# Opening of the mixing stage: first residual, second normalisation and last row copies in another order

## The chip, the cores and the metric

The kernel runs on one NeuronCore of a Trainium2 chip. The metric is the device time of one execution in microseconds (us); a time given for a kernel is the median of its runs.

## The reference, cut to what matters

The program is one decoder block on x of shape (8 sequences, 512 positions, 256 features) in float32, with three sublayers in a row. What is computed around the change is the end of the second sublayer and the beginning of the third:

```
x = x + windowed_attention(layernorm(x))          # first sublayer, result x1
x = x + cross_attention(layernorm(x), context)    # second sublayer, result x2
x = x + ffn(layernorm(x))                         # third sublayer
# ffn(t), 4 heads of 64, 8 experts:
#   y = layer_norm(t + mha(t)) * g1 + be1         # mha over the 8 sequences at one position
#   z = layer_norm(y + moe(y)) * g2 + be2         # each row goes to the expert with the largest logit
```

The attention of the third sublayer mixes the eight rows that share a position, one from each sequence. In the kernel this part is the mixing stage; t is the normalised x2 and t + mha(t) is called mixed.

## The kernel before, in words

Three programs follow each other, each of them a block of five instruction streams (SP, which issues transfers; POOL; DVE; ACT; PE) that order their work by semaphores. A block ends, and the next begins, when all five streams have arrived at its end.

The **attention program** does the first two sublayers, one sequence at a time, and closes with sequence 8 (n = B in the code). Its DVE writes x2 of that sequence in two halves (`residual`, L766, counted by x2_ready). SP then prepares the first group of the next stage: group g is 64 positions of each of the 8 sequences, that is 512 rows, held in the tile x_in as four tiles of 128 rows, with 16 partitions for each sequence. For sequences 0 to 6 the rows come back from DRAM (L554). For the last sequence they are copied inside the chip from x1_of(B), which is the tile xn, by four small transfers, one for each row tile c (L558); they need only the first half of x2. All eleven transfers count on group_loaded. Then `store_x2(B)` (L501) waits for the second half and stores x2 of the last sequence to DRAM, and SP reaches the end of the block. ACT has nothing more to do after its last copies.

The **mixing program** takes the 8 groups, n = 0 to 7, as a software pipeline written out by hand. In iteration n it mixes group n, projects group n + 1 (its normalised rows transposed, then q and k), and, from n = 1 on, routes group n - 1 (residual, second normalisation, logits, choice of expert, slots). Before iteration 0 the group 0 is normalised and projected.

- DVE: `ln_statistics(m)` waits for the load of group m, takes statistics (L92) and moments (L95). `ln_apply(m)` waits for the root and writes the normalised rows to the tile m_xn (L109); for m > 0 it waits until m_xnb is written, since m_xn holds one group. `maxima` (L2146) takes the maxima of the scores of two row tiles, `normalise(n, c)` (L2153, L2156) divides the exponentials of row tile c, `take_output` (L2162) adds a bias to an output. In iteration 0 the order is maxima, normalise 0, normalise 1, `ln_statistics(1)`, `ln_apply(1)`, normalise 2, normalise 3, outputs.
- POOL: `ln_first(m)` is the root of the variance of group m (an addition, L101, and a power, L103, called rstd). `bias(n, h)` (L2069) writes half h of the first residual, m_xnb = m_xn + b_o. Its order is ln_first(0), ln_first(1), then iteration 0: bias(0, 0), bias(0, 1), ln_first(2).
- PE: in iteration n it does the scores of both pairs (L2454, L2459), the values of group n (L2434), the transposes of the probabilities of row tiles 0 and 1 (L2469), `features(n)` (L2419: it transposes m_xn of group n + 1), values of row tile 0 (L2481), the four steps of q and k of group n + 1 (L2426) with the rest of the mixing between them, and from n = 1 on the routing (L2492, L2504, L2513, L2522 to L2530). The banks of ps_d are handed round in a fixed order: in iteration 0 `features` takes the bank of v0 and then that of v1, so it also waits until ACT has copied these.
- ACT: exponentials (L2334), copies of the turned probabilities (`turn`, L2343), of the values (L2364), of the transposed features (L2348), and q and k with bias (L2353, L2359). In iteration 0 the order is exps 0, exps 1, turn 0, exps 2, values 0 and 1, turn 1, features, exps 3, and so on.
- SP: `load_x(m)` loads group m to x_in by eight transfers (L2007), when `ln_apply(m - 1)` has ended. Behind load_x(n + 2) in its queue stand the weights of expert n (L2018, L2020), load_rows(n) (L2012), and in iteration 0 ten stores of filler rows (L2041).

The **expert program** then walks 39 tiles of sorted rows through their experts.

Of the kernel before, what the change touches and what calls it, by code (L numbers as in the profile page):

```python
# [26 lines left out]
B, S, D = 8, 512, 256  # L27
KD = D // P
TILES = S // P
# [113 lines left out]
def attention_program(nc, t, mem, later_loads, x_in, group_loaded, x2_stored):  # L143
# [3 lines left out]
    with ctx:  # L147
# [100 lines left out]
        ln_done = signal("ln_done", TILES)  # L248
# [7 lines left out]
        xT_ready = signal("xT_ready", KD)  # L256
# [50 lines left out]
        x2_ready = cross_signal("x2_ready", 2)  # L307
# [96 lines left out]
        with nc.Block() as block:  # L404

            @block.sync
            def _(sp):
# [146 lines left out]
                    sp.dma_start(x_in[s * POS:(s + 1) * POS, :, :],  # L554
                                 t["x2_groups"][0, s].rearrange("(c i) d -> i c d", i=POS)).then_inc(group_loaded.sem, 16)
                sp.wait_ge(x2_ready.sem, x2_ready.count(B, 1))
                for c in range(TILES):
                    sp.dma_start(x_in[(B - 1) * POS:B * POS, c, :],  # L558
                                 x1_of(B)[c * POS:(c + 1) * POS, 0, :]).then_inc(group_loaded.sem, 16)
                store_x2(B)  # L560
# [370 lines left out]
            def _(act):  # L931
# [245 lines left out]
                    iteration(n)  # L1177
                iteration(B - 1, last=True)
                closing(B - 1, B)

            @block.tensor
            def _(pe):
# [550 lines left out]
POS = 16  # L1733
# [79 lines left out]
def mixing_program(nc, t, mem, consts, keep, ahead, x_in, group_loaded, x2_stored):  # L1813

    ctx = ExitStack()
    with ctx:
# [179 lines left out]
        def post_norm_parts(n):  # L1996

            return (slice(0, 2), slice(2, TILES)) if isinstance(n, int) and n == NGROUPS else (slice(0, TILES),)

        with nc.Block() as block:  # L2000
# [51 lines left out]
            @block.gpsimd  # L2052
            def _(pool):
                nc.gpsimd.memset(half[:, :], -0.5).then_inc(consts_set.sem, 1)
                nc.gpsimd.memset(eps[:, :], EPS).then_inc(consts_set.sem, 1)
                nc.gpsimd.memset(ones16[:, :], 1.0).then_inc(consts_set.sem, 1)
                nc.gpsimd.memset(rows[:, :, :, 2 * D:ROW], 0.0).then_inc(consts_set.sem, 1)
                nc.gpsimd.memset(filler[:, :], 0.0).then_inc(consts_set.sem, 1)
                pool.wait_ge(consts_set.sem, CONSTS_SET - 2)
                nc.gpsimd.memset(filler[:, 2 * D:2 * D + 1], NO_TOKEN).then_inc(consts_set.sem, 1)  # L2060
                nc.gpsimd.tensor_scalar(b_qs[:, :], b_q[:, :], M_SCALE, None, ALU.mult).then_inc(consts_set.sem, 1)
                nc.gpsimd.tensor_copy(token[:, :], token0[:, :]).then_inc(token_next.sem, 1)
                def ln_first(m):
                    layernorm_rstd(nc, pool, moments, veps, eps[:, :], half[:, :], rstd, ln_moments, ln_veps, ln_rstd, m)

                def bias(n, half_):
                    pool.wait_ge(ln_done.sem, ln_done.count(n, TILES))
                    own = slice(2 * half_, 2 * half_ + 2)
                    nc.gpsimd.tensor_tensor(xnb[:, own, :], xn[:, own, :], b_o[:, :].unsqueeze(1).broadcast_to([P, 2, D]),  # L2069
                                            ALU.add).then_inc(xnb_ready.sem, 1)  # L2070

                def post_norm_rstd(n, k, own):
                    pool.wait_ge(ln1_moments.sem, ln1_moments.count(n, own.stop))
                    nc.gpsimd.tensor_tensor(veps1[:, own], moments1[:, own, 1], eps[:, own], ALU.add).then_inc(ln1_veps.sem, 1)
                    pool.wait_ge(ln1_veps.sem, ln1_veps.count(n, k + 1))
                    nc.gpsimd.tensor_tensor(rstd1[:, own], veps1[:, own], half[:, own], ALU.pow).then_inc(ln1_rstd.sem, 1)

                def number_rows(n):
                    if n >= 3:
                        sent = rows_sent[(n - 1) % 2]  # L2080
                        wait_apart(pool, pool_passed, sent.sem, sent.count((n - 1) // 2, 0))
                    wait_apart(pool, pool_passed, token_next.sem, token_next.count(n, 0))
                    nc.gpsimd.tensor_copy(rows[:, (n - 1) % 2, :, 2 * D], token[:, :]).then_inc(token_written.sem, 1)
                    wait_apart(pool, pool_passed, token_written.sem, token_written.count(n, 1))
                    nc.gpsimd.tensor_scalar(token[:, :], token[:, :], float(TILES * POS), None,
                                            ALU.add).then_inc(token_next.sem, 1)

                def send_rows(n, tiles=range(TILES)):
                    loaded = rows_loaded[(n - 1) % 2]
                    wait_apart(pool, pool_passed, loaded.sem, loaded.count((n - 1) // 2, 16 * B))  # L2090
                    wait_apart(pool, pool_passed, y_ready.sem, y_ready.count(n, TILES))
                    wait_apart(pool, pool_passed, slot_ready.sem, slot_ready.count(n, 1))
                    for c in tiles:
                        nc.gpsimd.indirect_dma_start(
                            out=t["sorted"], out_offset=bass.IndirectOffsetOnAxis(ap=slot[:, (n - 1) % 2, c:c + 1], axis=0),
                            in_=rows[:, (n - 1) % 2, c, :], in_offset=None).then_inc(rows_sent[(n - 1) % 2].sem, 16)

                def iteration(n, work=True, more=True):
                    if work:
                        for h in range(2):  # L2100
                            if n > 0:
                                pool.wait_ge(mixed_ready.sem, mixed_ready.count(n, h + 1))
                            bias(n, h)
                    if n > 0:
                        for k, own in enumerate(post_norm_parts(n)):
                            post_norm_rstd(n, k, own)
                        number_rows(n)
                    if more:
                        ln_first(n + 2)

                ln_first(0)
                pool.wait_ge(consts_set.sem, CONSTS_SET)
                ln_first(1)
                iteration(0)
                iteration(1)
                for n in range(2, NGROUPS):
                    iteration(n, more=n < NGROUPS - 2)
                    if n < NGROUPS - 1:
                        pool.wait_ge(yT_ready.sem, yT_ready.count(n, 2))
                    send_rows(n - 1)  # L2120
                send_rows(NGROUPS - 1, (0, 1))
                iteration(NGROUPS, work=False, more=False)
                send_rows(NGROUPS - 1, (2, 3))
                send_rows(NGROUPS)
                for sent in rows_sent:
                    pool.wait_ge(sent.sem, sent.count(NGROUPS // 2, 0))

            @block.vector
            def _(dve):
                def ln_statistics(m):  # L2130
                    if isinstance(m, int) and m == 0:
                        dve.wait_ge(group_loaded.sem, 16 * (B - 1 + TILES))
                    else:
                        dve.wait_ge(x_loaded.sem, x_loaded.count(m, 16 * B))
                    layernorm_statistics(nc, dve, x_in, stats, moments, passed, ln_stats, ln_moments, m)
# [97 lines left out]
                def iteration(n, project=True, more=True):  # L2233
                    route = not (isinstance(n, int) and n == 0)
                    maxima(n, 0)
                    maxima(n, 1)
                    normalise(n, 0)
                    if route:
                        mix(n, 0)
                    normalise(n, 1)  # L2240
                    if route:
                        mix(n, 1)
                    if route:
                        post_norm_statistics(n, whole)
                    else:
                        ln_statistics(1)
                    if project:
                        dve.wait_ge(xnb_ready.sem, xnb_ready.count(n, 2))
                        ln_apply(n + 1)
                    if route:  # L2250
                        post_norm_scale(n, whole)
                    normalise(n, 2)
                    if route:
                        post_norm_apply(n, 0, whole)
                    normalise(n, 3)
                    take_output(n, 0)
                    take_output(n, 1)
                    if more:
                        ln_statistics(n + 2)
                    if route:  # L2260
                        choose(n)
                    take_output(n, 2)
                    if route:
                        slots(n)
                    take_output(n, 3)
# [50 lines left out]
                whole = slice(0, TILES)  # L2316
                ln_statistics(0)
                ln_apply(0)
                iteration(0)
                for n in range(1, NGROUPS - 2):  # L2320
                    iteration(n)
# [619 lines left out]
```

## Time and profile before

| | |
|---|---|
| median of 3 runs | 1242.06 us (1239.85 to 1243.87) |
| time of the profiled execution | 1238.38 us |
| its span | 1236.7 us |
| mean granted clock of TensorE | 0.992 of full speed |
| busy share of the span | PE 94%, DVE 62%, ACT 43%, POOL 38% |
| attention program | up to about 685 us |
| mixing program | about 686 to 941 us |
| expert program | from about 942 us |

The times in the rows further down are microseconds from the start of the span of that one execution. PE is TensorE's matmuls, PEld its weight loads, DVE VectorE, ACT ScalarE, POOL GpSimd, SPq and ACTq the queues of transfers that SP and ACT issue. L2419 is line 2419 of the kernel. A name such as m_xn<-x_in,m_moments,m_rstd is the tile written and the tiles read. The granted clock is the clock that the throttle granted to TensorE, as a share of 2.4 GHz; it has two levels, 0.50 and 1.00.

### The profile page before, as it was taken

To read this page: it belongs to the slowest core of one execution; us is meant where nothing else is said; L and a number is where in the kernel's file an instruction comes from. 1 tells how busy PE (TensorE), PEld (TensorE's weight loads), DVE (VectorE), ACT (ScalarE), POOL (GpSimd) and SP (SyncE) were. 2 spreads that over 40 slices of the span, in tenths; PEclk is the share of its full clock that TensorE was granted. 3 is DMA by queue.
4 is the path that set the end of the run, shared out by engine and by line. 5 is a ranking of instruction groups with operands and counts; after the bars stand their busy time and mean duration, and the time that the engine had idled before them with its cause. 6 is when DMAs were issued, how large, how long until landed. Compare 5 with 4: busy or idle time off the path is not lost. (4 is left out here: it accounts for less than half of the span.)

```text
span 1236.7 us, 27459 instructions
## 1 busy us (share of the span) xinstructions
PE 1160.2 (94%) x8858; PEld 786.5 (64%) x8867; DVE 761.7 (62%) x2126; ACT 529.7 (43%) x1123; POOL 466.0 (38%) x678
## 2 busy tenths in 40 slices
PE   8999999999999999999898799999999999999996
PEld 3546465464554645546444456666666999999996
DVE  4555667856667577675546357666673655565654
ACT  5445454544544454544442345544433333333330
POOL 3334335244252441524421122443352444444444
PEclk9999999999999999999999989999999999999998
DMA  7233324043241432323212164544445111111210
GB/s 219 74 97 105 105 76 132 18 117 108 72 116 38 117 108 67 83 58 89 70 26 70 38 194 117 187 167 156 137 154 197 50 50 54 53 50 55 57 43 9
DMA packets 114285, 115.42 MB, mean 93 GB/s; under 512 B 29868, under 2 KB 100271, under 8 KB 114096
## 3 DMA queue, kind: packets, MB, share of 16 engines
q1 hardware_dynamic: 108816, 100.53, 28.3%
q0 software_dynamic: 4432, 12.66, 2.7%
q10 hardware_dynamic: 976, 1.45, 0.4%
q8 instruction: 34, 0.56, 0.2%
q14 instruction: 27, 0.22, 0.1%
HBM read 53.60 MB, written 23.30 MB: 62 GB/s over the span
## 5 line engine op out<-in xcount | busy, mean ns | idle before, releaser
L960 ACT ACTIVATE probs<-ps_b 128x512 f32<-128x512 f32 (+2 forms) x352 | 174.5, 537 | 91.6 <-PE ps_b L1422 36.5
L583 POOL TENSOR_SCALAR_AFFINE_SELECT probs<-probs 128x512 f32<-128x512 f32 x128 | 81.8, 639 | 266.3 <-ACT probs L960 262.9
L2827 PE MATMUL ps_c<-keep_w,e_hT 128*128 x624 | 141.0, 379 | 0.0
L2827 PEld LDWEIGHTS ps_c<-keep_w,e_hT 128*128 128x128 f32 x624 | 115.7, 190 | 14.1
L702 DVE CUSTOM_DVE_ANT_0 ps_a<-ps_a,mask_qk 128x256 f32<-128x256 f32 x224 | 89.0, 451 | 18.8 <-PE ps_a L1246 18.7
L696 DVE TENSOR_REDUCE top<-ps_a 128x2 f32<-128x512 f32 (+1 forms) x112 | 74.2, 684 | 28.7 <-PE ps_a L1246 27.8
L2788 ACT ACTIVATE e_yT<-ps_d 128x256 f32<-128x256 f32 x39 | 14.9, 384 | 172.6 <-PE ps_d L2806 172.6
L1246 PE MATMUL ps_a<-k_rows,q_rows 96*128 96x256 bf16 (+1 forms) x512 | 84.5, 260 | 4.6 <-DVE top L702 2.7
L1801 ACT ACTIVATE e_w_now<-keep_w 128x1024 f32 x78 | 78.1, 1049 | 22.8 <-issue 22.8
L1277 PE MATMUL ps_b<-q_rows,k_rows 98*128 98x256 bf16 (+1 forms) x512 | 75.3, 260 | 0.2
L2816 PE MATMUL ps_a<-e_yT,e_w_now 128*128 128x128 f32 x640 | 74.8, 275 | 0.3 <-ACT e_yT L2788 0.3
L2816 PEld LDWEIGHTS ps_a<-e_yT,e_w_now 128*128 128x128 f32 x640 | 73.1, 192 | 0.5 <-ACT e_yT L2788 0.5
L2816 PE MATMUL ps_b<-e_yT,e_w_now 128*128 128x128 f32 x608 | 71.0, 275 | 0.0
L2816 PEld LDWEIGHTS ps_b<-e_yT,e_w_now 128*128 128x128 f32 x608 | 69.4, 192 | 0.0
L570 POOL TENSOR_TENSOR parts<-rest,parts 128x512 bf16<-128x512 f32 x32 | 37.9, 1187 | 82.3 <-ACT parts L950 82.3
L1246 PEld LDWEIGHTS ps_a<-k_rows,q_rows 96*128 96x128 bf16 x512 | 39.9, 98 | 45.5 <-DVE top L702 11.9
L2426 PE MATMUL ps_d<-e_w_now,m_w_qkv 128*128 128x512 f32 x128 | 64.7, 633 | 1.6 <-ACT e_w_now L2348 0.9
L1320 PE MATMUL ps_c<-probs,v_ones 128*32 128x256 f32 (+1 forms) x1024 | 64.4, 359 | 0.0
L2731 POOL DMA_INDIRECT out<-e_result,e_token x39 | 40.4, 1036 | 60.1 <-DVE e_result L2778 58.3
L1204 PE MATMUL ps_d<-xT,w_qkv 128*128 128x512 f32 x128 | 62.6, 607 | 0.2
L2764 DVE TENSOR_TENSOR e_summed<-ps_c,e_yb 128x256 f32<-128x256 f32 x39 | 16.6, 425 | 63.1 <-PE ps_c L2827 63.1
L586 POOL TENSOR_SCALAR_AFFINE_SELECT probs<-probs 128x256 f32<-128x256 f32 x128 | 55.3, 432 | 0.0
(247 smaller groups left out, 2420.0 us busy)
## 6 DMA issues: line engine op xcount, KB each, us to landing
q_rows<-parts SPq DMA_DIRECT2D x96, 128.0 KB, 2.4
k_rows<-parts SPq DMA_DIRECT2D x96, 128.0 KB, 2.4
q_rows<-q_parts SPq DMA_DIRECT2D x96, 128.0 KB, 2.4
e_row<-sorted_rows SPq DMA_DIRECT2D x38, 258.0 KB, 2.7
keep_w<-in_e_w SPq DMA_DIRECT2D x16, 512.0 KB
keep_w<-in_e_w SPq DMA_DIRECT2D x8, 1024.0 KB
x_in<-in_x SPq DMA_DIRECT2D x8, 512.0 KB, 4.3
x_res<-in_x SPq DMA_DIRECT2D x8, 512.0 KB, 4.9
```

Of the source, the lines that this page charges most:

```text
L583: nc.gpsimd.affine_select(own, own, [[0, TILES], [1, P]], ALU.is_ge, keep_zero, base=0, channel_multiplier=-1).then_inc(probs_cut.sem, 1)
L696: nc.vector.tensor_reduce(top[:, c, first:first + heads], ps.rearrange("p (h k) -> p h k", h=heads), AX.X, ALU.max).then_inc(max_free.sem, 1)
L702: best = nc.vector.tensor_tensor_reduce(scores, scores, mask_qk[:, 1, :], 1.0, LEAST, ALU.add, ALU.max, top[:, c, first + i:first + i + 1])
L960: nc.scalar.activation(probs[:, user % 2, lo:lo + width], ps_exp[:, f % 2, 0:width], ACT.Exp).then_inc(exp_done.sem, 1)
L1204: mm = nc.tensor.matmul(ps, w_qkv[:, k, col:col + P], xT[:, k, :], start=(k == 0), stop=(k == KD - 1), skip_group_check=True)
L1246: mm = nc.tensor.matmul(ps[:, i * width:(i + 1) * width], q_rows[0:SPLIT_ROWS, k, q0:q0 + P], k_rows[0:SPLIT_ROWS, k, q0 + P - width:q0 + ...
L1277: mm = nc.tensor.matmul(ps[:, 256 * i:256 * i + q1 - q0], k_rows[:, h, kt * P:(kt + 1) * P], q_rows[:, h, q0:q1], start=(kt == 2), stop=Tr ...
L1320: mm = nc.tensor.matmul(ps_out[32 * j:32 * j + 32, g % 2, q0:q1], lhsT, rhs, start=(kt == order[0]), stop=True, skip_group_check=True)
L1801: nc.scalar.activation(self.w1_now[:, s, k, :], keep["w1"][:, k, bass.ds(e * DF, DF)], ACT.Copy).then_inc(self.w1_ready.sem, 1)
L2426: mm = nc.tensor.matmul(ps, w_qkv[:, k, j * P:(j + 1) * P], xT[:, k, :], start=(k == 0), stop=(k == KD - 1))
L2816: mm = nc.tensor.matmul(ps_h[s][:, f // 4, (f % 4) * P:(f % 4 + 1) * P], w1_now[:, s, k, f * P:(f + 1) * P], yT[:, s, k * P:(k + 1) * P], ...
L2827: mm = nc.tensor.matmul(ps_out[:, s, 0:D], hT[:, s, f, :], w2[:, bass.ds(e * KF * D + f * D, D)], start=(f == 0), stop=(f == KF - 1))
```

## The change

```diff
@@ sync, end of the attention program
-                for c in range(TILES):
+                for c in range(KD):
                     sp.dma_start(x_in[(B - 1) * POS:B * POS, c, :],
                                  x1_of(B)[c * POS:(c + 1) * POS, 0, :]).then_inc(group_loaded.sem, 16)
                 store_x2(B)
@@ scalar, end of the attention program
                 closing(B - 1, B)
+                act.wait_ge(ln_done.sem, ln_done.count(B, 0))
+                act.wait_ge(x2_ready.sem, x2_ready.count(B, 1))
+                for c in range(KD, TILES):
+                    act.dma_start(x_in[(B - 1) * POS:B * POS, c, :],
+                                  x1_of(B)[c * POS:(c + 1) * POS, 0, :]).then_inc(group_loaded.sem, 16)
@@ gpsimd, mixing program
                 def iteration(n, work=True, more=True):
                     if work:
                         for h in range(2):
-                            if n > 0:
-                                pool.wait_ge(mixed_ready.sem, mixed_ready.count(n, h + 1))
+                            pool.wait_ge(mixed_ready.sem, mixed_ready.count(n, h + 1))
                             bias(n, h)
-                    if n > 0:
-                        for k, own in enumerate(post_norm_parts(n)):
-                            post_norm_rstd(n, k, own)
-                        number_rows(n)
+                    for k, own in enumerate(post_norm_parts(n)):
+                        post_norm_rstd(n, k, own)
+                    number_rows(n)
                     if more:
                         ln_first(n + 2)
                 ln_first(0)
                 pool.wait_ge(consts_set.sem, CONSTS_SET)
+                for h in range(2):
+                    bias(0, h)
                 ln_first(1)
-                iteration(0)
+                ln_first(2)
                 iteration(1)
@@ vector, mixing program, iteration
                     if route:
                         post_norm_statistics(n, whole)
-                    else:
-                        ln_statistics(1)
-                    if project:
+                    if project and route:
                         dve.wait_ge(xnb_ready.sem, xnb_ready.count(n, 2))
                         ln_apply(n + 1)
@@ vector, mixing program, start
                 ln_statistics(0)
                 ln_apply(0)
+                ln_statistics(1)
+                dve.wait_ge(xT_ready.sem, xT_ready.next(-1, KD))
+                dve.wait_ge(xnb_ready.sem, xnb_ready.count(0, 2))
+                ln_apply(1)
                 iteration(0)
```

KD is 2 and TILES is 4. So two of the four row copies (c = 2 and 3) are issued by ACT behind its last work, and SP keeps c = 0 and 1 (before, all four). On POOL both halves of the residual of group 0 come ahead of the root of group 1 (before, behind it). On DVE the statistics and the normalisation of group 1 come ahead of the maxima of iteration 0 (before, behind its second normalise); the normalisation there waits until ACT has copied the transposed features of group 0 and POOL has written m_xnb of group 0, the two readers of m_xn. No instruction is added or removed but the waits. Iterations 1 to 7 are as before.

## Rows read from the trace of the kernel before

**Rows 1.** Waits, 662 to 745 us: total us, times, longest.

```profile
PE ps_d L2419 <- DVE m_xn L109: 5.4, 1, 5.4
DVE m_xn L109 <- POOL m_xnb L2069: 4.0, 1, 4.0
PE ps_a L2444 <- PEq L404: 3.3, 1, 3.3
```

**Rows 2.** Busy time by stage: us, then busy (count) by engine, PEclk, DMA share, GB/s.

```profile
686.00:690.00 4.00, 3.58 (x11) 1.29 (x11) 2.41 (x11) 0.00 (x0) 2.26 (x8) 0.66 0.40 127
...
708.30:714.00 5.70, 0.28 (x2) 0.24 (x2) 1.57 (x9) 3.03 (x12) 3.65 (x4) 0.76 0.00 0
...
756.00:784.00 28.00, 27.45 (x186) 18.91 (x183) 19.58 (x58) 13.77 (x46) 11.31 (x12) 1.00 0.40 133
...
886.00:888.00 2.00, 2.00 (x4) 0.68 (x2) 0.47 (x3) 0.00 (x0) 1.39 (x3) 0.50 0.42 163
```

**Rows 3.** Waits of SP's queue, 681 to 700 us.

```profile
SPq L404 <- PEq L404: 0.2, 1, 0.2
```

**Rows 4.** Timeline of SP's queue: start us, us, what, idle before.

```profile
682.22 2.46 SPq L558 DMA_DIRECT2D x_in<-xn  x4
684.72 0.58 SPq L501 DMA_DIRECT2D x_rows<-xn  x1
...
694.03 0.43 SPq L2007 DMA_DIRECT2D x_in<-x_rows  x1
```

**Rows 5.** Timeline of DVE, 662 to 745 us.

```profile
683.16 0.69 DVE L766 TENSOR_TENSOR xn<-ps_d,xn 128x512 f32<-128x512 f32 x1 [0.97 <-PE ps_d L1349]
...
686.01 1.40 DVE L92 BATCH_NORM_STATS2 m_stats<-x_in 128x6 f32<-128x256 f32 x4
...
689.38 1.38 DVE L109 TENSOR_SCALAR m_xn<-x_in,m_moments,m_rstd 128x256 f32<-128x256 f32 x4 [1.44 <-POOL m_rstd L103]
702.17 1.29 DVE L2146 TENSOR_REDUCE m_least<-ps_a 128x4 f32<-128x512 f32 x2 [11.40 <-PE ps_a L2459]
...
713.16 1.38 DVE L109 TENSOR_SCALAR m_xn<-x_in,m_moments,m_rstd 128x256 f32<-128x256 f32 x4 [3.98 <-POOL m_xnb L2069]
```

**Rows 6.** Source view of L558, its transfers.

```profile
DMA to landing us min/median/max: 1.8/1.8/1.8
```

**Rows 7.** Source view of L1101, ACT's own transfers: issue ns min/median/max.

```profile
L1101 ACTq DMA_DIRECT2D q_rows<-shiftT x16: 627/651/1261, 66.7 to 604.1; - x16
```

**Rows 8.** Source view of L2007, the loads of x_in.

```profile
DMA to landing us min/median/max: 2.0/2.3/3.4
```

**Rows 9.** Timeline of POOL, 662 to 745 us.

```profile
710.58 2.48 POOL L2069 TENSOR_TENSOR m_xnb<-m_xn,m_b_o 128x512 f32<-128x512 f32 x2
```

**Rows 10.** Timeline of ACT, 662 to 745 us.

```profile
691.18 1.08 ACT L2348 ACTIVATE e_w_now<-ps_d 128x512 f32<-128x512 f32 x2 [14.80 <-PE ps_d L2419]
...
709.74 1.10 ACT L2364 ACTIVATE e_w_now<-ps_d 128x512 f32<-128x512 f32 x2
710.69 0.64 ACT L2343 ACTIVATE m_probsT<-ps_c 128x512 f32<-128x512 f32 x1
```

**Rows 11.** Timeline of PE, 700 to 890 us.

```profile
707.24 1.04 PE L2469 MATMUL ps_c<-m_identf,e_row 128*128 128x128 f32 x8
713.72 2.21 PE L2419 MATMUL ps_d<-m_identf,m_xn 128*128 128x128 f32 x8 [5.44 <-DVE m_xn L109]
...
716.90 2.53 PE L2426 MATMUL ps_d<-e_w_now,m_w_qkv 128*128 128x512 f32 x4
...
738.98 1.61 PE L2419 MATMUL ps_d<-m_identf,m_xn 128*128 128x128 f32 x8
...
741.33 1.98 PE L2426 MATMUL ps_d<-e_w_now,m_w_qkv 128*128 128x512 f32 x4
...
885.20 3.66 PE L2426 MATMUL ps_d<-e_w_now,m_w_qkv 128*128 128x512 f32 x4
```

**Rows 12.** Source view of L2012, the loads of rows that run beside weight loads.

```profile
DMA to landing us min/median/max: 2.0/2.3/7.1
```

## The prediction

> **What bounds the kernel now.** I read the page's busy shares first: PE works 94% of the span, so time is won where PE stands still or runs slowly, and nowhere else. In the table of busy time by stage, an iteration in the middle of the mixing keeps PE at work for 27.45 of 28.00 us, while between 708.3 and 714.0 PE works 0.28 of 5.70 us [rows 2]. The list of waits names the reason: PE's transposes of group 1 wait 5.4 us for the normalised rows, and that normalisation waits 4.0 us for the first residual on POOL; at the block's start PE waits 3.3 us for the other streams [rows 1]. Then the timelines, engine by engine, tell what each of these waits would become. After iteration 0 every stream starts from what the one before it has ended, so a gain there moves all that follows, the 39 expert steps included. I found no transfer behind it that is due at a fixed moment.
>
> **Part 1, the row copies.** SP issues the four copies in 2.46 us from 682.22, about 0.615 each, and only then, at 684.72, the store of x2, for 0.58 [rows 4]. The second half of x2 which the store needs is written by 683.16 + 0.69 = 683.85 [rows 5]. SP is the last stream at the end of the block: its own wait there is 0.2 us, PE's 3.3 [rows 1, 3]. With two copies less SP is done with them at 682.22 + 1.23 = 683.45, the store waits for x2 until 683.85 and is issued at about 683.89: 684.72 - 683.89 = 0.83 us earlier, and the end of the block with it. ACT's two copies start at 682.22 as well; the waits put ahead of them hold nothing up, since no other work of the attention stands behind them. An issue of ACT takes 0.65 us at the median, 1.26 at most [rows 7], and a copy of this kind lands 1.8 us after its start [rows 6]. So the last lands at 682.22 + 0.65 + 1.8 = 684.67, at worst 682.22 + 1.26 + 1.8 = 685.28. DVE's statistics, at 686.01 now [rows 5], would come at 685.18: hidden at the median, 0.1 lost at worst. I take 0.83; the bounds are 0.73 and 0.83, and 0 if it is not SP that the block waits for.
>
> **Part 2, group 1 ahead of the maxima.** I keep the old times here and leave the 0.83 for the end. The normalisation of group 0 ends at 689.38 + 1.38 = 690.76 [rows 5]. From there two things run side by side. POOL does the first residual: two instructions, 2.48 us [rows 9], 690.8 to 693.3, in a stretch where it stands idle; the root of group 1 waits behind them, and its input comes only after the landing that follows here. SP loads group 1; its eighth transfer is issued at 694.03 [rows 4] and lands 2.3 us later at the median, 696.3, 3.4 at most [rows 8]. The statistics, moments, addition and power then take what they take for group 0, 689.38 - 686.01 = 3.37 us [rows 5]: 699.7. The normalisation takes 1.38, to 701.1. Its two other waits are over long before: ACT's copies at 691.18 + 1.08 [rows 10], POOL at 693.3. Queued behind this work on DVE are the maxima, which PE's scores release at 702.17 [rows 5]: 1.1 us of margin. So the new work costs nothing, because DVE has an idle stretch of 11.40 us there; without that cover it would cost its own length. With the longest landing, 3.4 instead of 2.3, the margin is used up and nothing is lost.
>
> Freed later: the stretch between DVE's second and third normalise loses the statistics, the wait and the application of group 1, so the third normalise comes as soon as ACT's exponentials allow it.
>
> **What is late next on PE.** PE ends the transposes of the probabilities at 707.24 + 1.04 = 708.28 [rows 11]. The transposes of group 1 no longer wait for m_xn but for the banks of the values: ACT copies the two from 709.74, 1.10 us together [rows 10], the first until about 710.3. PE would start at 710.4 instead of 713.72; 2.1 us of the 5.4 stay. From that start to the start of q, an undisturbed iteration takes 741.33 - 738.98 = 2.35 us [rows 11], with the same copies by ACT between; ACT is free for them at 711.33, when its copy of the turned probabilities is done [rows 10]. So q starts at 712.75 instead of 716.90: 4.15 us. Besides, TensorE's clock is low at that place now: q took 2.53 us instead of 1.98 [rows 11], the granted clock of 708.3 to 714 is 0.76 [rows 2], and PE had stood still for 5.4 us before. If it stays at 2.4 GHz through 2.1 us of idleness, another 0.55 goes. From there to the end of the iteration PE has work without gaps, and its partners shift with it.
>
> **Transfers that move.** load_x(2) follows the normalisation of group 1, which ends at 701.1 instead of 713.16 + 1.38 = 714.54 [rows 5]. Everything behind it on SP (weights of expert 0, rows of group 0, ten filler stores) starts 13 us earlier, and all of it is needed in a later iteration. It lands beside engines that read nothing of it: worth 0.
>
> **Sum.** 4.15 + 0.55 + 0.83 = 5.5 us. The profiled execution took 1238.38 us, its span 1236.7 and 1.7 around it; it would take 1232.9. It stands 3.7 below the median of the three runs, 1242.06. I forecast against the median: 1242.06 - 5.5 = 1236.5.
>
> **Rivals.**
>
> A, likeliest: as summed, 1236.5. For it: idle stretches that fill, and a margin of 1.1 us. Chance 0.45.
>
> B, the clock falls again although the pause is short. It fell after 3.3 us of idle PE (mean 0.66 in 686 to 690) and after 5.4 us (0.76) [rows 1, 2]; 2.1 us lies below both, which speaks against it. Its price lies between the 0.55 of q alone and one whole fall: at 885.20 the same four matmuls took 3.66 us instead of 1.98 [rows 11], 1.68 more, at a granted clock of 0.50 [rows 2]. I take 1.6, nearer to the row in which PE has work throughout: 3.9 us of gain, 1238.2. Chance 0.28.
>
> C, the load of group 1 is late, and the wait that stood before PE's transposes stands before the maxima. Transfers of the same shape landed up to 7.1 us after issue where weights were loaded beside them [rows 12]; 694.03 + 7.1 + 3.37 + 1.38 = 705.9, 3.7 behind the 702.17 of the maxima. All of iteration 0 would slip by that: 5.5 - 3.7 = 1.8 of gain, 1240.3. It decides from a landing 3.4 us after issue. Against it: no load of x_in took longer than 3.4 [rows 8], and weights stand behind this one in the queue. Chance 0.09.
>
> D, one half of the change doesn't do what it says: the block waits for another stream, not SP (5.5 - 0.83 = 4.7, 1237.4). Against it is SP's wait of 0.2 [rows 3]. Chance 0.08.
>
> E, slower: the clock in the steady iterations. The fall at 885.20 came with PE at work throughout, behind a run of short matmuls (the logits) that stands in each of iterations 1 to 6; in the other five the clock stayed at 1.00 there, the row of 756 to 784 being one of them [rows 2, 11]. All of them start 5.5 us earlier. If the fall comes in all six, the five new ones cost 5 x 1.68 = 8.4 us; with B's fall as well the sum is 8.4 - 3.9 = 4.5 us slower, 1246.6. It decides from three new falls (5.0 us against 3.9). For it: nothing in the change controls it. Against it: one of six now. Chance 0.10.
>
> By the Trainium skill ("TensorE: Matmul & The Clock Gate", Part 1: The HAM clock gate) the gate watches how busy the array has lately been, free-running, not set anew when a kernel starts; the same code may then meet a fall in one run and none in the next. The trace agrees so far as one iteration of six shows a fall (0.50 in 886 to 888). By that rule B and E are drawn anew in each execution, whatever the change does.
>
> **How the numbers follow.** About 0.3% of the time, 3.7 us, is what a measurement of this kernel can tell from no change. A gives more with a margin of 1.8 us, against runs that spread over 4.0: 0.88 of its 0.45 beyond the bound, the rest within. B stands at the bound: 0.55 of 0.28. C is within, mostly; D 0.65 of its 0.08. Together 0.40 + 0.15 + 0.01 + 0.05 = 0.61 faster by over 0.3%, 0.30 within, and of E about the chance of its upper half and of something unseen, 0.09 slower. The range of 8 in 10 reaches below A to where the profiled execution's own sum lies, 1232.9, and a bit of spread, and above it to C: 1232.5 to 1241.0.
>
> **What would show it.** PE's idle time before the transposes of group 1 about 2 us, ended by ACT's copy of the values; DVE's statistics of group 1 near 695.5 and its normalisation ended before the maxima start; SP's store of x2 near 683.9 and the statistics of group 0 near 685.2; clock 1.00 where q of iteration 0 runs, four matmuls in 1.98 us. The prediction is wrong if the maxima of iteration 0 start behind the normalisation, if the idle time shows up before another PE instruction of iteration 0, or if the mixing ends less than 3 us earlier with the clock undisturbed.

## The result: 3 to 4 us faster, with the clock taking back part of the gain

The changed kernel takes 1238.87 us (median of 19 runs, 1233.66 to 1242.01), the kernel before 1242.06 (19 runs, 1239.20 to 1244.44): a ratio of 0.9969 [0.9959, 0.9978], so 2.7 to 5.1 us less (3.9 by the ratio; the medians differ by 3.2). The forecast was 5.5 us less, 1236.5. The sign is right and the time lies inside the range, but the gain was put too high: 5.5 lies beyond the interval. The trace shown here is of a run of 1235.61 us, 3.3 below its median, as the trace of the kernel before was of one 3.7 below.

Waits of the changed kernel, 676 to 745 us (total us, times, longest), which answer to [rows 1]:

```profile
DVE m_stats L92 <- DMA x_in<-x_rows: 5.4, 1, 5.4
...
DVE m_xn L109 <- POOL m_rstd L103: 3.0, 2, 1.5
...
PE ps_a L2451 <- PEq L404: 2.3, 1, 2.3
...
PE ps_d L2426 <- ACT e_w_now L2371: 2.1, 1, 2.1
...
PE ps_d L2426 <- DVE m_xn L109: 1.1, 1, 1.1
```

The 5.4 us in which PE waited for the normalised rows of group 1 are gone; the 1.1 us left for m_xn are the start of group 0. PE's transposes of group 1 now wait 2.1 us for ACT (line 2371 copies the values out of their banks). DVE waits 5.4 us as well, but for the load of group 1, in a stretch where nothing else is ready for it. PE's wait at the block's start went from 3.3 to 2.3.

The queue of SP at the boundary, which answers to [rows 4]:

```profile
682.26 1.19 SPq L558 DMA_DIRECT2D x_in<-xn  x2
683.92 0.40 SPq L501 DMA_DIRECT2D x_rows<-xn  x1
```

The store is issued at 683.92 (forecast 683.89) and takes 0.40 instead of 0.58, which is why the boundary shrank by a little more than forecast.

DVE of the changed kernel, which answers to [rows 5]:

```profile
685.03 1.40 DVE L92 BATCH_NORM_STATS2 m_stats<-x_in 128x6 f32<-128x256 f32 x4
...
695.21 1.41 DVE L92 BATCH_NORM_STATS2 m_stats<-x_in 128x6 f32<-128x256 f32 x4 [5.42 <-DMA x_in<-x_rows]
...
698.65 1.38 DVE L109 TENSOR_SCALAR m_xn<-x_in,m_moments,m_rstd 128x256 f32<-128x256 f32 x4 [1.51 <-POOL m_rstd L103]
704.23 1.29 DVE L2151 TENSOR_REDUCE m_least<-ps_a 128x4 f32<-128x512 f32 x2 [4.19 <-PE ps_a L2466]
```

The statistics of group 1 stand at 695.21 and their normalisation ends at 700.03, ahead of the maxima, which still wait for PE. The 4.19 us of that wait are not margin won: PE itself is late, as its timeline shows. It answers to [rows 11]:

```profile
679.55 3.62 PE L1354 MATMUL ps_d<-w_o,oT 128*128 128x256 f32 x16
685.44 2.32 PE L2451 MATMUL ps_a<-m_mask_pos,m_ident 128*128 128x512 bf16 x10 [2.27 <-PEq L404]
688.87 1.73 PE L2426 MATMUL ps_d<-m_identf,m_xn 128*128 128x128 f32 x8 [1.11 <-DVE m_xn L109]
691.34 10.18 PE L2433 MATMUL ps_d<-e_w_now,m_w_qkv 128*128 128x512 f32 x16 [0.74 <-ACT e_w_now L2355]
702.50 0.59 PE L2461 MATMUL ps_a<-m_mask_pos,m_ident 128*128 128x512 bf16 x2 [0.97 <-ACT e_w_now L2366]
...
709.30 1.04 PE L2476 MATMUL ps_c<-m_identf,e_row 128*128 128x128 f32 x8
712.47 1.15 PE L2426 MATMUL ps_d<-m_identf,m_xn 128*128 128x128 f32 x8 [2.14 <-ACT e_w_now L2371]
...
714.42 1.98 PE L2433 MATMUL ps_d<-e_w_now,m_w_qkv 128*128 128x512 f32 x4 [0.22 <-ACT e_w_now L2355]
...
724.82 0.59 PE L2461 MATMUL ps_a<-m_mask_pos,m_ident 128*128 128x512 bf16 x2 [0.24 <-issue]
```

In this execution q of iteration 0 takes the 1.98 us that case A put. But the projection of group 0, sixteen matmuls ahead of the first scores, takes 10.18 us, where the kernel before took 7.13. PE of the kernel before, from the last attention output (L1349) to the first scores and to those of iteration 1:

```profile
679.50 3.62 PE L1349 MATMUL ps_d<-w_o,oT 128*128 128x256 f32 x16
686.42 3.58 PE L2444 MATMUL ps_a<-m_mask_pos,m_ident 128*128 128x512 bf16 x10 [3.30 <-PEq L404]
...
692.32 7.13 PE L2426 MATMUL ps_d<-e_w_now,m_w_qkv 128*128 128x512 f32 x16 [0.74 <-ACT e_w_now L2348]
700.44 0.59 PE L2454 MATMUL ps_a<-m_mask_pos,m_ident 128*128 128x512 bf16 x2 [0.98 <-ACT e_w_now L2359]
...
727.85 0.59 PE L2454 MATMUL ps_a<-m_mask_pos,m_ident 128*128 128x512 bf16 x2 [0.24 <-issue]
```

The table by stage of the changed kernel gives the cause (us, busy time by engine, granted clock, DMA share, GB/s):

```profile
691.00:698.00 7.00, 6.66 (x9) 2.81 (x10) 1.78 (x8) 0.98 (x2) 2.13 (x4) 0.54 0.24 71
710.00:714.00 4.00, 1.86 (x20) 1.35 (x17) 0.87 (x2) 4.00 (x14) 0.00 (x0) 1.00 1.12 298
```

At 0.54 mean, most of the seven microseconds ran at the lower level, 1.2 GHz, although PE was at work nearly throughout. Such a stretch is called a fall here; the prediction had put none at this place.

### The profile page after: what moved, and what is told of

It is laid out like the page before. It is cut to its first block and busy times, and to the rows that moved or that the text cites. A ratio compares the mean times of both kernels' runs of the same rounds, so it can differ in the third digit from the quotient of the medians.

```text
span 1233.9 us, 27461 instructions
## 1 busy us (share of the span) xinstructions
PE 1160.1 (94%) x8858; PEld 786.9 (64%) x8867; DVE 761.3 (62%) x2126; ACT 529.6 (43%) x1123; POOL 466.8 (38%) x678
```

## Experiments

What one trace shows of the clock is one draw, so the opening was read in all traces. The table gives, from PE's timelines, in us: the pause between the last attention output and the block's first matmul (in e3, e4 and e6 partly filled); the sixteen matmuls of the projection of group 0; iteration 0 (from its scores to those of iteration 1); the four matmuls of q in it; the whole way from the last attention output to the scores of iteration 1; and what is left of the span after these.

| kernel | pause | projection | iteration 0 | q | opening | rest |
|---|---|---|---|---|---|---|
| before | 3.30 | 7.13 | 27.41 | 2.53 | 44.73 | 508.85 |
| changed, first trace | 2.27 | 10.18 | 22.32 | 1.98 | 41.65 | 509.08 |
| changed, second (e8) | 2.27 | 8.83 | 23.67 | 3.20 | 41.66 | 510.40 |
| changed, third (e10) | 2.27 | 8.78 | 23.63 | 2.79 | 41.56 | 511.77 |
| changed, fourth (e11) | 2.27 | 7.13 | 23.71 | 3.37 | 40.00 | 510.54 |
| e1, split alone | 2.27 | 8.63 | 27.29 | 2.40 | 45.08 | 509.80 |
| e2, order alone | 3.30 | 7.13 | 23.72 | 3.38 | 41.03 | 510.40 |
| e3, changed, PE filled | 2.27 | 7.13 | 23.68 | 3.27 | 40.12 | 510.67 |
| e4, before, PE filled | 3.29 | 7.13 | 27.74 | 2.84 | 45.05 | 512.58 |
| e5, values first | 2.27 | 7.13 | 20.58 | 1.98 | 36.87 | 510.50 |
| e6, values first, PE filled | 2.27 | 7.13 | 20.58 | 1.98 | 36.87 | 512.10 |
| e7, root first | 2.27 | 7.13 | 23.72 | 3.06 | 40.11 | 510.33 |
| e9, values first, one queue | 3.30 | 7.13 | 20.59 | 1.98 | 37.90 | 509.03 |
| e12, before, values first | 3.30 | 10.19 | 28.06 | 3.18 | 48.42 | 510.36 |

The way up to the opening is not in the table. The last attention output ends at 683.1 to 683.7 us in nine traces and at 684.8 to 685.1 in five (e1, e4, e5, e10, e11); in these the granted clock is 0.98 over 600 to 683 us (e1, e4, e5) or over 100 to 200 (e10, e11), in the nine 1.00. So spans also differ for reasons that lie ahead of the change.

**The two halves apart.** e1 keeps the split of the row copies and puts POOL and DVE back into the order of before; e2 keeps the order and lets SP issue all four copies:

```diff
 e2, from the changed kernel
-                for c in range(KD):
+                for c in range(TILES):
                     sp.dma_start(x_in[(B - 1) * POS:B * POS, c, :], ...
 ...
-                act.wait_ge(ln_done.sem, ln_done.count(B, 0))
-                act.wait_ge(x2_ready.sem, x2_ready.count(B, 1))
-                for c in range(KD, TILES):
-                    act.dma_start(x_in[(B - 1) * POS:B * POS, c, :], ...
```

> The kernel before with the split of the four row copies alone (two on ACT). The changed kernel's trace showed the mixing block starting 1.0 us earlier, but also the granted clock of TensorE at 0.50 for 6.8 us in the projection of group 0, where the four q and k steps took 10.18 us instead of 7.13. Theory 1 (the clock took what is missing of the gain): the block starts about 1.0 us earlier here too, and since it is the earlier start that lets PE pause ahead of the transposes of group 0, the low clock can fall into the projection here too: between 1.0 us faster (no such fall) and 2.0 us slower (a fall in each execution), 1241.0 to 1244.0. Rival theory 2 (the gain of iteration 0 is lost behind it, to transfers that start earlier): 1.0 us faster in each run, 1241.0, since no transfer but x2's moves.

> The kernel before with the new order on POOL and DVE alone; SP issues all four row copies. Theory 1: the block starts as in the kernel before, PE's filling matmuls run at the low clock up to the transposes as there, the projection keeps the high clock in about as many executions as before, and iteration 0 is 5 us shorter: 1237. Theory 2: the gain is the changed kernel's less the 1.0 us of the boundary, 2.2 us: 1239.9.

e1: 1241.32 us against 1240.77 for the kernel before in the same job, ratio 0.9997 [0.9987, 1.0007]. e2: 1236.96, ratio 0.9965 [0.9952, 0.9978]. The order alone gives as much as the whole change, and the split alone nothing that can be measured. Yet the table shows the split doing its part: the block starts 1.03 us earlier after the last output. In e1's trace it is lost at once in the projection, PE's timeline:

```profile
693.30 8.63 PE L2431 MATMUL ps_d<-e_w_now,m_w_qkv 128*128 128x512 f32 x16 [0.74 <-ACT e_w_now L2353]
```

And e2, with the pause of 2.1 us but no split, has the fall in q instead:

```profile
692.67 7.13 PE L2428 MATMUL ps_d<-e_w_now,m_w_qkv 128*128 128x512 f32 x16 [0.74 <-ACT e_w_now L2350]
...
712.71 3.38 PE L2428 MATMUL ps_d<-e_w_now,m_w_qkv 128*128 128x512 f32 x4
```

**PE kept at work over the boundary.** Filler matmuls compute nothing that is used. e3 puts more of them into the pauses around the block's start of the changed kernel (5 behind the last output, 15 instead of 10 ahead of the transposes, 3 behind these); e4 does the same in the kernel before, with 9 in place of 5. The diff is e3's:

```diff
                         output(m, f"out2_{i}", oT2, w_o2)
+                    keep_warm(ps_max[:, 0, :], 5)
 ...
-                keep_warm(10)
+                keep_warm(15)
                 features(-1)
+                keep_warm(3)
```

> The changed kernel with matmuls that fill PE's pauses around the block boundary: 5 more of 128x512 behind the last output of the attention, 15 instead of 10 ahead of the transposes of group 0, 3 behind them. They compute nothing that is used. Theory 1: without the pauses the clock stays at 1.00 in the projection (7.1 us), and the whole gain of about 6 us shows: 1236, 2.5 to 3 below the changed kernel. Theory 2: no difference to the changed kernel, 1238.9, whatever the clock does in the projection.

> The control: the same filling in the kernel before (9 matmuls behind the last output, as its pause is longer, then 15 and 3). Theory 1: in the kernel before the low clock falls mostly into the filling matmuls, which hide it, so that little is to be had: 1241 to 1242. Theory 2: no difference, 1242. If filling is worth as much here as in the changed kernel, the clock's fall is not tied to the change, and theory 1 falls in its second half.

e3: 1234.55 us, ratio 0.9950 [0.9937, 0.9963]. e4: 1243.33, ratio 1.0018 [1.0009, 1.0026]. In e3's trace the projection is back at 7.13, and q, past the filler's reach, still falls:

```profile
691.78 7.13 PE L2434 MATMUL ps_d<-e_w_now,m_w_qkv 128*128 128x512 f32 x16
...
712.04 3.27 PE L2434 MATMUL ps_d<-e_w_now,m_w_qkv 128*128 128x512 f32 x4
```

That would fit a filling that pays only where a fall was to be had in the projection, as in the changed kernel; but e3's interval overlaps that of the changed kernel by a little, so whether it pays is not settled. Why e4 is 0.2% slower is open: in its trace the opening is 0.3 us longer (in q), the last attention output ends 1.95 us later than in the trace of the kernel before, and the rest of the span is 512.58 us, the longest of all.

**The next wait taken away.** In the changed kernel PE waits for ACT's copies of the values, which stand behind the exponentials of row tile 2 (`exps(n, 2)`). e5 puts them ahead of these, and with them the copies of the turned probabilities and of the features, in iteration 0 alone:

```diff
                     exps(n, 0)
                     exps(n, 1)
+                    if not route:
+                        values(n, 0)
+                        values(n, 1)
                     turn(n, 0)
-                    exps(n, 2)
-                    values(n, 0)
-                    values(n, 1)
+                    if route:
+                        ...
                     turn(n, 1)
                     if project:
                         features(n)
+                    if not route:
+                        exps(n, 2)
                     exps(n, 3)
```

e6 is e5 with the fillers of e3.

> The changed kernel with ACT's order in iteration 0 altered: the copies of the two values, the two copies of turned probabilities and the transposed features come ahead of the exponentials of row tile 2. It takes away the 2.1 us that PE still pauses there in the changed kernel, waiting for ACT's copy of the values. Theory 1 (that pause is what is late next, and with it the clock can fall in q): PE's transposes of group 1 start about 2 us earlier, q of iteration 0 about 1.9 us; the exponentials of row tile 2 come later and give some 0.6 us back at the third transposes; 1 to 2 us below the changed kernel, 1237 to 1238 against 1238.9. Theory 2 (the gain of iteration 0 is lost behind it anyway): as the changed kernel, within 0.5 us.

> The last kernel with the filling matmuls of the third experiment as well (5 behind the attention's last output, 15 ahead of the transposes of group 0, 3 behind). Theory 1: pauses at both places are gone, so the low clock stays out of the projection and of q, 1 to 2 us below the changed kernel kept warm: 1233, 0.6% below the kernel before. Theory 2: as the changed kernel.

e5: 1233.16 us against 1241.92 for the kernel before in this job, ratio 0.9931 [0.9917, 0.9944]. e6: 1231.75, ratio 0.9916 [0.9902, 0.9930], 10.4 us by the ratio and the best of all versions. PE of e5 shows the pause gone and q at full speed:

```profile
701.32 0.59 PE L2467 MATMUL ps_a<-m_mask_pos,m_ident 128*128 128x512 bf16 x2 [0.98 <-ACT e_w_now L2366]
...
708.12 1.04 PE L2482 MATMUL ps_c<-m_identf,e_row 128*128 128x128 f32 x8
709.00 1.04 PE L2432 MATMUL ps_d<-m_identf,m_xn 128*128 128x128 f32 x8
...
710.93 1.98 PE L2439 MATMUL ps_d<-e_w_now,m_w_qkv 128*128 128x512 f32 x4 [0.31 <-ACT e_w_now L2355]
...
721.90 0.59 PE L2467 MATMUL ps_a<-m_mask_pos,m_ident 128*128 128x512 bf16 x2 [0.24 <-issue]
```

The table by stage of e6 has the clock at 1.00 over the projection and over the second half of iteration 0:

```profile
692.00:700.00 8.00, 7.04 (x16) 2.87 (x17) 1.79 (x8) 2.75 (x4) 2.19 (x3) 1.00 0.20 57
710.00:721.00 11.00, 10.41 (x50) 4.68 (x48) 4.95 (x16) 6.09 (x20) 1.21 (x2) 1.00 1.07 325
```

Iteration 0 lasts 20.58 us, 3.1 below the 23.7 of the traces in which q fell: 22.32 - 20.58 = 1.74 from the shorter wait and 23.7 - 22.32 = 1.4 from the clock. The time fell by more than the 1 to 2 us expected: 0.9969 - 0.9931 is 4.7 us. The 1.6 beyond 3.1 are not settled. The four traces of the changed kernel lost 1.6 us on the mean to falls in the projection (10.18, 8.83, 8.78 and 7.13 against 7.13) and e5's lost none, but whether e5's other runs lose less there too, no trace shows.

**POOL's order alone.** e7 is the changed kernel with the root of group 1 ahead of the residual of group 0 again:

```diff
                 pool.wait_ge(consts_set.sem, CONSTS_SET)
+                ln_first(1)
                 for h in range(2):
                     bias(0, h)
-                ln_first(1)
                 ln_first(2)
```

> The changed kernel with POOL's old order: the root of group 1 ahead of the first residual, DVE as changed. The residual takes 2.49 us and the normalisation waits for it: 698.5 + 2.5 + 1.4 = 702.4 in the changed kernel's times, against scores that are ready at about 701.1 where the clock does not fall in the projection (704.2 where it does). Both theories: DVE's maxima start about 1.2 us behind the scores without a fall, with none lost in a fall; read from the trace, not from the time.

e7 took 1235.72 us in one run. DVE's timeline:

```profile
701.67 1.38 DVE L109 TENSOR_SCALAR m_xn<-x_in,m_moments,m_rstd 128x256 f32<-128x256 f32 x4 [4.11 <-POOL m_xnb L2074]
702.96 1.28 DVE L2151 TENSOR_REDUCE m_least<-ps_a 128x4 f32<-128x512 f32 x2
```

The normalisation now waits 4.11 us for POOL and pushes the maxima to 702.96, 1.3 us behind the end of PE's scores (700.48 + 1.16 = 701.64, from its timeline). Iteration 0 still lasts 23.72 us, as in the traces of the changed kernel with q at the low clock. ACT's timeline shows what took the lateness up: its wait for the turned probabilities, 0.28 us here and 1.48 in e11:

```profile
707.48 0.60 ACT L2350 ACTIVATE m_probsT<-ps_c 128x512 f32<-128x512 f32 x1 [0.28 <-PE ps_c L2476]
...
709.34 1.11 ACT L2371 ACTIVATE e_w_now<-ps_d 128x512 f32<-128x512 f32 x2
```

So ACT's copies of the values, which release PE's transposes, come only 0.09 us later after the first scores than in e11 (709.34 - 699.95 against 710.45 - 701.15). The 1.3 us of DVE at the maxima cost next to nothing because ACT had a wait of its own behind them.

**The same kernel, traced again.** e8, e10 and e11 are the changed kernel, unedited.

> The changed kernel once more, for its clock. Theory 1: the mechanics are those of the first profile (the block 1.0 us earlier, the pause of PE 2.1 us), and what differs between executions is where the clock falls: in the projection of group 0 (10.2 us against 7.1), in q of iteration 0 (3.4 against 2.0), or in neither; time and clock go together, 1235 us at a mean clock of 0.993 and 1242 at 0.988. Theory 2: times differ at the same placing of the falls.

> The changed kernel once more, for the place of the clock's falls. So far four of five kernels with the new order had the fall in q of iteration 0 (3.1 to 3.4 us instead of 1.98) and two of the changed kernel's two looks one in the projection. Theory 1: one or both again, and from the scores of iteration 0 to those of iteration 1 either 22.3 us (no fall in q) or 23.7 (a fall). Theory 2: another length at the same clock.

> The changed kernel a fourth time, for the same count, with the same expectations: projection 7.1, or 8.8 to 10.2 us with a fall; scores to scores 22.3 or 23.7 us.

They took 1236.95, 1239.82 and 1237.11 us. The 2.9 us between e8 and e10 do not lie in the opening (41.66 and 41.56): 1.5 lie ahead of it, 1.4 behind. e11's PE, to set beside the first trace:

```profile
693.04 7.13 PE L2433 MATMUL ps_d<-e_w_now,m_w_qkv 128*128 128x512 f32 x16 [0.74 <-ACT e_w_now L2355]
701.15 0.59 PE L2461 MATMUL ps_a<-m_mask_pos,m_ident 128*128 128x512 bf16 x2 [0.98 <-ACT e_w_now L2366]
...
711.12 1.14 PE L2426 MATMUL ps_d<-m_identf,m_xn 128*128 128x128 f32 x8 [2.13 <-ACT e_w_now L2371]
...
713.07 3.37 PE L2433 MATMUL ps_d<-e_w_now,m_w_qkv 128*128 128x512 f32 x4
```

The two traces are mirror images: the first has its fall in the projection and none in q, the fourth the other way round, and the second and third (8.83 and 3.20, 8.78 and 2.79) have both. The waits up to the transposes of group 1 are the same to 0.01 us; what differs is the clock. e11's granted clock over 710 to 714 is 0.81, where the first trace had 1.00:

```profile
693.00:701.00 8.00, 7.13 (x16) 2.96 (x16) 2.41 (x10) 2.75 (x4) 2.34 (x3) 1.00 0.19 58
710.00:714.00 4.00, 2.88 (x17) 1.83 (x18) 0.87 (x2) 4.00 (x16) 0.00 (x0) 0.81 0.96 321
```

**Does the split belong to the fall in the projection?** e9 is e5 without the split (e2's edit on top), e12 the kernel before with e5's edit, that is without split and with the old order.

> The fifth experiment's kernel (new order on POOL and DVE, ACT copies the values first) with all four row copies on SP again. Theory 1: the split starts the block 1.0 us earlier, but the pauses of PE around the boundary then let the clock fall into the projection in a part of the executions (1.5 to 3.1 us each time), so that its own worth is near 0: the same as the fifth experiment within 1 us, 1233 against a kernel before of 1242. A rival for the split: its 1.0 us stands by itself, and this is 1.0 us slower than the fifth experiment in each run.

> The control for the fifth experiment: the kernel before, with ACT's copies of the values, turned probabilities and features ahead of the exponentials of row tile 2 in iteration 0. There PE's transposes still wait for the first residual and the normalisation of group 1, so the exponentials of row tile 2 come only after these: no gain, and up to 1.5 us (the length of four exponentials) lost. Scores to scores 27.4 us in the kernel before; 27.4 to 29 here.

e9: 1235.83 us against 1243.29 for the kernel before in this job, ratio 0.9942 [0.9928, 0.9956]. Its opening is 1.03 us longer than e5's, which is the split to the hundredth, and its ratio 0.11% higher (1.4 us), but the intervals overlap. e12 took 1243.87 us in one run; iteration 0 gains nothing there (28.06 against 27.41), since PE waits for the normalisation and not for the values:

```profile
692.61 10.19 PE L2432 MATMUL ps_d<-e_w_now,m_w_qkv 128*128 128x512 f32 x16 [0.74 <-ACT e_w_now L2348]
...
717.05 2.21 PE L2425 MATMUL ps_d<-m_identf,m_xn 128*128 128x128 f32 x8 [5.44 <-DVE m_xn L109]
```

And it has the long projection without any split, so the fall there doesn't need one. That the shorter boundary makes it likelier is possible and not shown: of the traces without added fillers it came in four of seven with the split and in one of four without; with fillers in none of three.

The ten filler matmuls that stand ahead of the transposes in these eleven traces tell more. In four of them they ran slowly, 3.23 to 3.86 us instead of 2.32 (before, e5, e7, e9), and there the projection took 7.13; in the five with a long projection they took 2.32; in e2 and e11 neither was slow. So a fall came at this boundary in six of seven traces with the split and in three of four without. In the fillers it cost 0.1 us at most (the projection begins 5.90 to 6.01 us behind the first filler in all eleven), in the projection 1.5 to 3.1.

## Why the forecast came out high, step by step

**Part 1, 0.83 us: right, a little under.** SP's wait was the one that mattered: the pause fell from 3.30 to 2.27, by 1.03 us; the shorter issue of the store makes up 0.18 of it. ACT's copies landed in time, 2.0 us after issue where the working had 1.8, and the statistics began at 685.03 (forecast 685.18). SP's 2.46 us of issues [rows 4] became 1.19, and no landing got shorter (1.8 us on SP as before). The Trainium skill ("DMA: Bandwidth & Descriptors", Issuing engines are not separate DMA queues) says that issuing from several engines saves only the time of the issue itself. The trace agrees.

**Part 2, 4.15 us: the waits came as worked out, one step behind them was put 0.40 too long.** The pause is 2.14 us, ended by ACT's copy of the values, as worked out from ACT's timeline. DVE's margin was put at 1.1 us; in e11, where PE is on time, DVE waits 1.13 us for the scores. From the transposes to q the working took 2.35 us from a steady iteration, and it is 714.42 - 712.47 = 1.95. Where q doesn't fall, iteration 0 is 27.41 - 22.32 = 5.09 us shorter, against 4.15 + 0.55 = 4.70 forecast; the 0.40 is the difference.

**The 0.55 us for the clock: the step that failed.** Case A let the clock stay at 2.4 GHz through 2.1 us of idleness, arguing that earlier falls came after 3.3 and 5.4. Of the seven traces with this pause at about its length or, in e7, split in two (four of the changed kernel, e2, e3, e7), q ran slower in six; of the three in which ACT's order takes the pause away (e5, e6, e9), in none. Where it fell, q took 2.79 to 3.38 us, longer than the 2.53 of before, because the slow stretch now lies in q and no longer in the transposes ahead of it (1.14 us in e11, 2.21 before [rows 11]). What the fall takes is 23.7 - 22.32 = 1.4 us; in place of the 0.55 gained, those traces have q 0.26 to 0.85 slower than before. This is rival B, mechanism and place, with 1.6 for its price. That its time, 1238.2, lies within 0.7 us of the measured one is in part luck: q lost only 1.0 us on the mean of the four traces of the changed kernel, and the rest of the shortfall lay where B had none.

**What no case had: the projection of group 0.** Its fall takes 1.5 to 3.1 us (8.63 to 10.19 against 7.13) and came in three of four traces of the changed kernel, 1.6 us on the mean, more than the 1.0 of the falls in q. The prediction put this term at nothing. In [rows 2] the clock was low at this boundary too, 0.66 in 686 to 690, but under the filler matmuls, where it cost nothing, and I took that place for the fall's own. It can lie some microseconds later, in matmuls that count; what decides between the two places stays open.

The terms together: 1.03 + 5.09 less what each trace lost to its falls gives the 3.08, 3.07, 3.17 and 4.73 us by which the openings are shorter than before, 3.5 on the mean, against 3.2 between the medians. The nearness proves little: it sets four traces against a single one of the kernel before, whose projection took 7.13, and with the old order e1 and e12 lost 1.5 and 3.1 us there.

**The other rivals.** C did not come: the statistics of group 1, which wait for its load, began at 695.21, near the 695.5 forecast (over all loads of that line the landing took 2.3 us at the median, 3.7 at most). D did not, as the 1.03 shows. E did not either: past the opening the kernels of the old order have 508.85 to 512.58 us left (four traces, mean 510.4), those of the new order with ACT's old order 509.08 to 511.77 (seven, mean 510.5). The steady iterations of the changed kernel had no fall in the first trace and one in each of the others, near 800 us in e8, 885 in e10 and 775 in e11, where E asked for six and the kernel before had one. The moved transfers, put at 0, show no cost in these rests either.

**The rule on the clock.** Four traces of one kernel gave 10.18, 8.83, 8.78 and 7.13 us for the same sixteen matmuls. By the Trainium skill ("TensorE: Matmul & The Clock Gate", Part 1: The HAM clock gate) the gate is free-running, so that the same code meets it differently from run to run. The four traces agree. I drew from it that falls come "whatever the change does". For q that was wrong: whether it falls is drawn, but in these traces only where the pause stands.

Of the signs named ahead, PE's pause, the statistics and the end of the normalisation of group 1, the store of x2 and the statistics of group 0 came; q at full clock came in one trace of four. What the mixing gains with the clock undisturbed cannot be read, as each of the four traces has a fall in the opening.

**Open:** whether the earlier start makes the fall in the projection likelier, and why the fall lies there in some traces and in the fillers in others; why e4 is slower; where 1.6 us of e5's gain come from; and whether the split's 1.03 us reach the time of the changed kernel, which e1 and the pair of e5 and e9 leave between nothing and the whole.

## What to carry to other kernels

When a wait is removed, read at once what the engine will wait for next, and price that rest as well: here the next wait was two copies in ACT's order, and moving them gave about as much again as the change itself (4.7 us by the ratios, beside 3.9). A pause on PE can cost more than its length, since a stretch at half the clock may follow it: the pause cut from 5.4 to 2.1 us shortened iteration 0 by 5.1 us where the clock then stayed up and by 3.7 where it fell in q, and cutting the last 2.1 us gave another 3.1 where it had fallen. Where falls are drawn anew in each execution, take several traces of the same kernel before a slow stretch is put down to an edit.

## What was not expected of the hardware

A pause of 2.1 us was followed by a stretch at the low clock in six traces of seven (q at 2.79 to 3.38 us instead of 1.98); with the pause of 5.4 us of the old order it was four of four (2.40 to 3.18). And the time of a run goes with how long the clock is low in it: on the mean, the runs of the changed kernel with a mean granted clock of 0.993 took 1235.3 us (five), those with 0.991 1238.7 (seven), those with 0.988 1241.9 (three). That spread, 6.6 us for the same program, is larger than the gain.
